# Another order of the steps on every engine of a software-pipelined graph kernel

## What was changed

```diff
--- before.py
+++ after.py
@@ -62,50 +62,50 @@
 
 
 BANK, OTHER_BANKS = 512, 2
-SPAN, DEPTH = 40.0, 7
+SPAN, DEPTH = 40.0, 6
 POOL_STEPS = {
-    ("V", 0, 0): 23.066, ("SQ", 0, 0): 34.829, ("M", 0, 0): 36.132, ("V", 1, 0): 41.972, ("M", 0, 2): 43.701,
-    ("M", 0, 3): 44.948, ("M", 0, 4): 49.259, ("TP", 0, 0): 50.443, ("M", 0, 1): 52.018, ("TP", 0, 1): 52.859,
-    ("TP", 0, 2): 57.492, ("TP", 0, 3): 58.126, ("M", 1, 0): 60.128, ("SQ", 1, 0): 64.559, ("M", 1, 2): 66.365,
-    ("M", 0, 5): 67.272, ("TP", 1, 0): 67.729, ("M", 0, 6): 68.582, ("TP", 1, 3): 69.222, ("MST", 0, 0): 69.856,
-    ("M", 1, 1): 69.860, ("M", 1, 4): 70.018, ("M", 1, 6): 70.541, ("M", 1, 5): 72.872, ("TP", 1, 2): 73.475,
-    ("M", 1, 3): 73.896, ("TP", 1, 1): 74.221, ("U", 0, 0): 77.963, ("MST", 1, 0): 88.232, ("U", 1, 0): 97.410,
-    ("HT", 0, 0): 118.649, ("M1", 0, 0): 122.361, ("M2", 0, 0): 124.785, ("MSG", 0, 0): 128.435,
-    ("GB", 0, 0): 131.516, ("GA", 0, 0): 134.179,
+    ("V", 0, 0): 5.722, ("SQ", 0, 0): 10.441, ("M", 0, 0): 11.416, ("V", 1, 0): 11.785, ("M", 0, 2): 16.676,
+    ("TP", 0, 0): 17.867, ("M", 0, 6): 19.238, ("M", 0, 1): 22.280, ("TP", 0, 1): 22.607, ("M", 0, 5): 23.143,
+    ("M", 1, 0): 25.490, ("M", 0, 4): 28.136, ("M", 0, 3): 30.928, ("TP", 1, 0): 33.248, ("TP", 0, 2): 36.295,
+    ("SQ", 1, 0): 36.676, ("TP", 0, 3): 36.917, ("MST", 0, 0): 37.555, ("TP", 1, 1): 39.824, ("M", 1, 2): 40.202,
+    ("M", 1, 1): 42.906, ("M", 1, 5): 46.564, ("TP", 1, 3): 48.548, ("M", 1, 3): 49.525, ("TP", 1, 2): 50.058,
+    ("M", 1, 4): 53.431, ("U", 0, 0): 53.948, ("M", 1, 6): 55.209, ("MST", 1, 0): 56.003, ("U", 1, 0): 72.424,
+    ("HT", 0, 0): 90.700, ("M1", 0, 0): 91.707, ("M2", 0, 0): 94.952, ("MSG", 0, 0): 98.576, ("GA", 0, 0): 106.577,
+    ("GB", 0, 0): 107.646,
 }
 SELECT_STEPS = {
-    ("SELECT", 0, 0): 52.514, ("SELECT", 0, 1): 55.078, ("SELECT", 0, 2): 59.683, ("SELECT", 0, 3): 64.240,
-    ("SELECT", 0, 4): 67.212, ("SELECT", 0, 5): 68.687, ("SELECT", 0, 6): 70.381, ("SELECT", 0, 7): 74.025,
-    ("SELECT", 0, 8): 76.238, ("SELECT", 0, 9): 79.674, ("SELECT", 0, 10): 82.687, ("SELECT", 0, 11): 85.251,
-    ("SELECT", 0, 12): 89.612,
+    ("SELECT", 0, 0): 23.540, ("SELECT", 0, 1): 27.576, ("SELECT", 0, 2): 28.593, ("SELECT", 0, 3): 34.500,
+    ("SELECT", 0, 4): 36.690, ("SELECT", 0, 5): 42.071, ("SELECT", 0, 6): 47.237, ("SELECT", 0, 7): 50.150,
+    ("SELECT", 0, 8): 51.072, ("SELECT", 0, 9): 52.200, ("SELECT", 0, 10): 55.312, ("SELECT", 0, 11): 58.574,
+    ("SELECT", 0, 12): 59.694,
 }
 ACT_STEPS = {
-    ("FIRST", 0, 0): 52.322, ("STD", 0, 0): 60.042, ("FIRST", 1, 0): 73.443, ("STD", 1, 0): 75.640,
-    ("LOG", 0, 0): 79.784, ("SQH", 0, 0): 105.547, ("NEW", 0, 0): 143.559, ("SQO", 0, 0): 194.749,
+    ("FIRST", 0, 0): 25.357, ("STD", 0, 0): 30.513, ("FIRST", 1, 0): 48.824, ("STD", 1, 0): 50.342,
+    ("LOG", 0, 0): 51.863, ("SQH", 0, 0): 85.322, ("NEW", 0, 0): 114.915, ("SQO", 0, 0): 173.941,
 }
 VECTOR_STEPS = {
-    ("TABLE", 0, 1): 37.260, ("TABLE", 0, 2): 40.078, ("TABLE", 0, 3): 44.427, ("TABLE", 0, 4): 55.073,
-    ("TABLE", 1, 1): 62.355, ("TABLE", 1, 2): 64.003, ("TABLE", 1, 3): 65.692, ("TABLE", 1, 4): 66.756,
-    ("FOLD", 0, 1): 68.472, ("FOLD", 0, 2): 69.239, ("FOLD", 0, 3): 69.828, ("FOLD", 0, 4): 70.642,
-    ("FOLD", 0, 5): 71.487, ("FOLD", 0, 6): 71.993, ("FOLD", 0, 7): 72.132, ("FOLD", 0, 8): 72.134,
-    ("FOLD", 0, 9): 74.610, ("FOLD", 0, 10): 75.506, ("FOLD", 0, 11): 76.158, ("FOLD", 0, 12): 77.619,
-    ("EXT", 0, 0): 79.088, ("EXT", 0, 1): 80.757, ("FOLD", 1, 1): 84.149, ("FOLD", 1, 2): 87.366,
-    ("FOLD", 1, 3): 87.765, ("FOLD", 1, 4): 91.289, ("FOLD", 1, 5): 91.964, ("FOLD", 1, 6): 93.043,
-    ("FOLD", 1, 7): 100.123, ("FOLD", 1, 8): 100.365, ("FOLD", 1, 9): 100.404, ("FOLD", 1, 10): 100.424,
-    ("FOLD", 1, 11): 101.280, ("FOLD", 1, 12): 101.511, ("EXT", 1, 0): 104.763, ("EXT", 1, 1): 106.298,
-    ("VARH", 0, 0): 123.104, ("CENTRE", 0, 0): 180.901, ("CENTRE", 0, 1): 199.076, ("VARO", 0, 0): 211.564,
+    ("TABLE", 0, 1): 0.687, ("TABLE", 0, 2): 10.714, ("TABLE", 0, 3): 12.919, ("TABLE", 0, 4): 13.852,
+    ("TABLE", 1, 1): 14.457, ("TABLE", 1, 2): 20.420, ("TABLE", 1, 3): 22.485, ("FOLD", 0, 1): 25.172,
+    ("FOLD", 0, 2): 25.940, ("TABLE", 1, 4): 28.195, ("FOLD", 0, 3): 30.566, ("FOLD", 0, 4): 31.187,
+    ("FOLD", 0, 5): 31.995, ("FOLD", 0, 6): 32.879, ("FOLD", 0, 7): 33.667, ("FOLD", 0, 8): 35.765,
+    ("FOLD", 0, 9): 36.502, ("FOLD", 0, 10): 36.801, ("FOLD", 0, 11): 38.522, ("FOLD", 0, 12): 40.246,
+    ("EXT", 0, 0): 40.633, ("EXT", 0, 1): 42.654, ("FOLD", 1, 1): 43.615, ("FOLD", 1, 2): 43.967,
+    ("FOLD", 1, 3): 51.513, ("FOLD", 1, 4): 53.735, ("FOLD", 1, 5): 55.005, ("FOLD", 1, 6): 55.478,
+    ("FOLD", 1, 7): 55.781, ("FOLD", 1, 8): 57.472, ("FOLD", 1, 9): 58.812, ("FOLD", 1, 10): 58.928,
+    ("FOLD", 1, 11): 59.654, ("FOLD", 1, 12): 61.874, ("EXT", 1, 0): 62.525, ("EXT", 1, 1): 70.357,
+    ("VARH", 0, 0): 78.795, ("CENTRE", 0, 0): 150.474, ("CENTRE", 0, 1): 172.114, ("VARO", 0, 0): 175.289,
 }
...
 PE_STEPS = POOL_STEPS | SELECT_STEPS
 PAIRS = range(0, NPAIR + DEPTH)
```

More of the change, by code:

```diff
@@ L97 @@
+    ("FOLD", 1, 3): 51.513, ("FOLD", 1, 4): 53.735, ("FOLD", 1, 5): 55.005, ("FOLD", 1, 6): 55.478,
+    ("FOLD", 1, 7): 55.781, ("FOLD", 1, 8): 57.472, ("FOLD", 1, 9): 58.812, ("FOLD", 1, 10): 58.928,
+    ("FOLD", 1, 11): 59.654, ("FOLD", 1, 12): 61.874, ("EXT", 1, 0): 62.525, ("EXT", 1, 1): 70.357,
+    ("VARH", 0, 0): 78.795, ("CENTRE", 0, 0): 150.474, ("CENTRE", 0, 1): 172.114, ("VARO", 0, 0): 175.289,
 }
 GPSIMD_STEPS = {
-    ("NARROW", 0, 0): 0.439, ("NARROW", 1, 0): 28.226, ("STAT", 0, 0): 33.962, ("STAT", 0, 1): 56.137,
@@ L100 @@
[L100 to L104, removed]
+    ("NARROW", 0, 0): 2.916, ("NARROW", 1, 0): 22.308, ("STAT", 0, 0): 26.191, ("STAT", 0, 1): 31.714,
@@ L105 @@
+    ("STAT", 1, 0): 47.982, ("STAT", 1, 1): 53.057, ("RATT", 0, 0): 58.676, ("AMP", 0, 0): 79.701,
+    ("ATT", 0, 0): 79.790, ("YPART", 0, 0): 82.483, ("YH", 0, 0): 83.144, ("ROOTH", 0, 0): 95.058,
+    ("H", 0, 0): 95.927, ("M2R", 0, 0): 104.270, ("M2R", 0, 1): 104.996, ("RH", 0, 0): 111.506,
+    ("NARG", 0, 0): 118.334, ("MINUS", 0, 0): 131.259, ("PLUS", 0, 0): 132.082, ("ZPART", 0, 0): 138.566,
+    ("YO", 0, 0): 148.560, ("ROOTO", 0, 0): 187.164, ("OUT", 0, 0): 188.836,
 }
 SYNC_STEPS = {
-    ("LOAD_X", 0, 0): 50.551, ("LOAD_ADJ", 0, 0): 52.325, ("LOAD_X", 1, 0): 56.584, ("LOAD_ADJ", 1, 0): 61.717,
@@ L108 @@
-    ("STORE", 0, 0): 281.099,
+    ("LOAD_X", 0, 0): 13.568, ("LOAD_ADJ", 0, 0): 34.193, ("LOAD_ADJ", 1, 0): 44.705, ("LOAD_X", 1, 0): 52.827,
+    ("STORE", 0, 0): 252.251,
 }
```

## The computation

```python
s1, s2   = einsum(adj, h_mod), einsum(adj, h_mod * h_mod)     # mean, std
mx, mn   = max(where(adj, h_mod, -1e9), 2), min(where(adj, h_mod, 1e9), 2)
m_all    = concat([m, m * log_deg / 4.86, m * 4.86 / log_deg])
x        = layernorm(x + concat([x, m_all]) @ W_post + b_post)
msg      = relu(adj @ relu(relu(x @ W1 + b1) @ W2 + b2))
r, z, n  = sigmoid(.), sigmoid(.), tanh(i_n + r * h_n)        # GRU on (msg, x)
out      = layernorm(x + (1 - z) * n + z * x)
```

## Where the time went without the edit

| | |
|---|---|
| time, median of 3 (lowest to highest) | 712.49 us (712.02 to 712.8) |
| profiled execution: time, span | 707.14 us, 705.2 us |
| TensorE matmul busy | 623.3 us (88%) |
| VectorE busy | 595.4 us (84%) |
| ScalarE busy | 474.8 us (67%) |
| GpSimd busy | 371.8 us (53%) |
| granted TensorE clock, mean | 0.978 |
| chain that ended last | PE 66%, DVE 22%, ACT 5%, issue 4%, POOL 2% |
| fold on VectorE, `ext <- main_ps` (L858) | 384 of 1224 ns, 469.9 us |
| table load of ScalarE (listed at L668) | 30 of 1283 ns, 38.5 us |

### Its profile

How to read it: one execution, slowest core, us unless ns; L and a number is a source line. 1 busy time by engine, 2 the same in 40 slices (tenths; PEclk the granted TensorE clock), 3 DMA queues, 4 the chain that set the end, 5 groups by cost and what they waited for, 6 DMA issues and landing times.

```text
span 705.2 us, 16569 instructions
## 1 busy us (share of the span) xinstructions
PE 623.3 (88%) x5831; PEld 433.9 (62%) x5831; DVE 595.4 (84%) x687; ACT 474.8 (67%) x944; POOL 371.8 (53%) x676
## 2 busy tenths in 40 slices
PE   4888999999999999999999999999999999998841
PEld 3566666667666666766666676666666666665520
DVE  5889899889898998989899898989988898989700
ACT  2664668777776877777676867777686777867411
POOL 3242536465465556645565665546465654645454
PEclk9999999999999999999999999999999999999956
DMA  3100000000100001010100000010010101000001
GB/s 92 39 21 20 17 4 20 20 20 21 27 20 19 9 21 28 20 27 21 27 2 20 27 21 27 20 29 19 1 27 21 27 21 27 1 9 2 8 0 22
DMA packets 22345, 14.61 MB, mean 21 GB/s; under 512 B 11768, under 2 KB 22138, under 8 KB 22266
## 3 DMA queue, kind: packets, MB, share of 16 engines
q1 hardware_dynamic: 20902, 13.26, 7.0%
q10 hardware_dynamic: 1364, 0.30, 0.2%
HBM read 11.46 MB, written 2.10 MB: 19 GB/s over the span
## 4 chain that ended last, share of the span: by engine, by line
PE 66%; DVE 22%; ACT 5%; issue 4%; POOL 2%; ACTq 1%; DVEq 0%; POOLq 0%
PE main_ps L499 25%; DVE ext L858 21%; PE pool_ps L478 6%; PE pool_ps L490 5%; PE pool_ps L588 4%; PE pool_ps L539 4%; PE pool_ps L574 4%; PE pool_ps L448 3%; PE pool_ps L541 3%; PE pool_ps L540 3%; PE pool_ps L554 2%; PE pool_ps L561 2%; PE pool_ps L468 1%; ACT onehot L704 1%; PE pool_ps L548 1%
## 5 line engine op out<-in xcount | busy, mean ns | idle before, releaser
L858 DVE TENSOR_TENSOR ext<-main_ps,ext 128x1024 f32<-128x1024 f32 x384 | 469.9, 1224 | 62.0 <-PE main_ps L499 50.0
L499 PE MATMUL main_ps<-onehot,tab_t 32*128 32x256 f32 x3328 | 243.6, 403 | 15.4 <-DVE ext L858 11.4
L499 PEld LDWEIGHTS main_ps<-onehot,tab_t 32*128 32x128 f32 x3328 | 149.6, 184 | 79.3 <-DVE ext L858 42.4
L704 ACT ACTIVATE onehot<-pool_ps,mbias 128x512 f32<-128x512 f32 (+1 forms) x224 | 143.1, 654 | 37.2 <-PE pool_ps L490 36.9
L478 PE MATMUL pool_ps<-ident,table 128*128 128x128 f32 x416 | 72.7, 288 | 20.8 <-ACT n_parts L747 10.9
L490 PE MATMUL pool_ps<-adjt_all,match 128*128 128x256 bf16 x448 | 83.5, 279 | 8.5 <-ACT onehot L704 3.9
L655 ACT ACTIVATE tab_t<-pool_ps 128x512 f32<-128x512 f32 (+1 forms) x128 | 65.8, 521 | 35.2 <-PE pool_ps L478 35.1
L478 PEld LDWEIGHTS pool_ps<-ident,table 128*128 128x128 f32 x416 | 46.2, 141 | 54.7 <-ACT onehot L704 19.0
L870 DVE TENSOR_TENSOR table<-table,c_val 128x104 f32<-128x104 f32 (+3 forms) x128 | 75.0, 586 | 5.2 <-ACT c_val L655 4.5
L490 PEld LDWEIGHTS pool_ps<-adjt_all,match 128*128 128x128 bf16 x448 | 30.2, 98 | 50.1 <-issue 20.7
L1133 POOL TENSOR_TENSOR r_h<-n_parts,rz 128x256 f32<-128x256 f32 x16 | 11.8, 739 | 83.9 <-ACT n_parts L747 83.9
(11 more groups left out here) (131 smaller groups left out, 995.5 us busy)
## 6 DMA issues: line engine op xcount, KB each, us to landing
adj_f<-in_adj_tr SPq DMA_DIRECT2D x32, 256.0 KB, 3.0
x_t<-in_x_tr SPq DMA_DIRECT2D x32, 64.0 KB, 2.1
out<-y_out SPq DMA_DIRECT2D x16, 128.0 KB, 2.9
match<-in_match SPq DMA_DIRECT2D x1, 448.0 KB, 4.5
w_ext<-in_w_post ACTq DMA_DIRECT2D x2, 48.0 KB
w_ms<-in_w_post ACTq DMA_DIRECT2D x2, 48.0 KB
ident<-in_ident SPq DMA_DIRECT2D x1, 64.0 KB
w_sum<-in_w_post ACTq DMA_DIRECT2D x1, 48.0 KB
```

The source lines that it names most:

```text
L499: return pe.matmul(main_ps[:, at:at + N], tab_t[b][rows, i * P:(i + 1) * P], onehot[i // 2][rows, t * N:(t + 1) * N], start=True, stop=True)
L704: act.activation(onehot[d][:, 0:n], pool_ps[:, c:c + n], ACT.Relu, bias=mbias[:]).then_inc(emptied, 1)
L858: dve.tensor_tensor(ext[b][:], main_ps[:, c:c + 2 * BANK], ext[b][:], ALU.max).then_inc(folded, 1)
```

## Timing with the edit

Faster: a run takes 0.51% less time than it did.

| | before | after |
|---|---|---|
| median of 20 runs | 708.5 us | 706.24 us |
| ratio to before, 95% interval | | 0.9949 (0.9932 to 0.9967) |
| profiled span | 705.2 us | 703.5 us |
| one pair in the middle | 40.57 us | 40.34 us |
| TensorE, VectorE busy | 623.3, 595.4 us | 627.0, 610.2 us |

A forecast was written before the change was run, and what follows sets the result against it. TensorE's 38.3 us of work in a 40.59 us pair capped the gain at about 2.3 us. Up to 1.42 us hidden, less about 0.7 us new waiting, nets 0.7 us a pair, about 11 us in 16 pairs: 702 us, 692 to 716.

The forecast's parts named there:

- The gates: TensorE's idle time before the table transpose, behind the sigmoid's table load: 0.77 us a pair, forecast to be hidden.
- The post product (U): TensorE's idle time after the second graph's post product, until ScalarE empties that bank: 0.65 us, forecast to be hidden.
- the crowd of square root and logarithm: Both, each with a table load, stand close together on ScalarE: about 0.7 us of new waiting a pair expected.
- It also spreads VectorE's table steps among folds: A further advantage claimed for the new order on VectorE; no size of its own was given.
- Fill and drain: Start and end of the kernel: should change little, as the instructions and their dependences are the same.
- The sum: Net gain over the whole kernel: 0.7 us a pair, about 11 us in 16 pairs, giving 702 us.
- a crowd on ScalarE: Strongest opposing case: ScalarE holds up two shared banks by 2 us a pair, giving 721 us; chance of slower 0.23.

## Review

### Why the prediction was right in direction and three times too large

The main cause of the outcome: TensorE no longer waits for the banks of the gates and of the post product, 1.03 us a pair, but 0.8 us of it is lost again, mostly because in the new order VectorE's steps with two SBUF inputs run into GpSimd's steps. The pair, the time between two graph pairs in the middle of the run, went from 40.57 to 40.34 us. With seven GpSimd steps cut to one column of 64 the new order takes 39.41 us a pair, while the old order with the same cut stays at 40.59: without these meetings the new order would have been worth over a microsecond a pair.

- The gates. The prediction put the exposed table load of the sigmoid at 0.77 us a pair, hidden behind a selection and the other gates. Right in the trace: TensorE's wait there was 0.81 us and is gone. A run does not isolate it: with the second gates and the match that follows put back ahead of the selection, TensorE waited 0.62 us there again, but the pair grew by 2.33 us, as VectorE then ran dry.
- The post product (U). The prediction took 0.65 us of idle TensorE from the chain of waits. Wrong in size: a table transpose (four matmuls) ran in that gap, off the chain, and TensorE was idle 0.22 us. A gap between two pieces of the chain is not idle time of the engine; its timeline has to be read.
- ScalarE. The prediction allowed 0.7 us a pair of new waits, at the crowd of square root and logarithm. The new waits for ScalarE are 0.25 us a pair net, and none stands at that crowd; the largest, 0.38 us, comes from the tanh's table load ahead of a transpose. Moving the tanh alone took the pair to 39.44 us.
- VectorE. This is the step that failed: "It also spreads VectorE's table steps among folds" stood there as an advantage, with no cost against it. In the old order the table steps and the maxima behind the folds (`ext_h`, `ext_r`) stood nearly all in pauses of GpSimd; in the new one some of them met GpSimd's steps, `ext_r` grew from 418 to 920 ns in the mean, and TensorE's waits for VectorE rose from 0.24 to 0.70 us a pair. Cutting only two GpSimd steps, `h` and `z_part`, to one column gave 0.61 us a pair back.
- Fill and drain. "Should change little" held at the start (0.68 us earlier) but not at the end: the last two starts of `h`, a GpSimd step that comes once a pair, lie 2.4 us further apart, as much as ten pairs win. The traces show part of it: in the middle `h` starts 19.98 us behind the second graph's post product in the old order and 14.30 in the new, in the last pair, which runs alone, 9.41 and 8.79, so the old order had more to shed there. It was not tested.
- The sum. 0.7 us a pair over 16 pairs, 11 us, was forecast, from 712.49 us. 0.23 us over 14 pairs, 3.25 us, came, less 1.6 us net at the two ends: 1.7 us between the profiled spans. The medians of 20 runs lie 2.26 us apart, and the ratio gives 3.6 us, of which a part is the clock. That 706.24 us lies in the range is partly luck: the three runs of before that the forecast started from were 4 us above the median of 20 (708.5 us), and the range allowed for a crowd on ScalarE where there was none.

The two causes of the loss, the meetings and the tanh's table load, are not separate sums. The tanh moved alone won 0.90 us a pair, the seven steps cut alone 0.93, both together 0.90. With the tanh moved, the first graph's VectorE steps no longer met GpSimd's, and of the other meetings that of the second graph's `ext_r` (0.95 us) was left. With the steps cut, the meetings were gone and the tanh's wait of 0.4 us stayed. With both, the tanh's load held up the post product's bank by 0.38 us instead. So either change pays back the 0.8 us; which limit is then left in the pair was read from the traces and not tested further.

### What to carry to other kernels

When only the order of instructions changes, their durations need not stay: here `ext_r` went from 418 to 920 ns. List VectorE's steps with two inputs in SBUF and GpSimd's steps that read SBUF, and check where they fall beside each other, before counting a spread as a gain. A busy time that rises with the same instructions was the sign of such meetings here. Where the engines' lists wait for each other in a ring, a delay of 0.4 us can shift all that follows: here single waits did not add up (0.90 and 0.93 us gave 0.90 together), so a wait read from one trace is a guess at what its removal wins.

### What the runs showed of the hardware

Time in which a step of VectorE is held up is listed as busy: 595.4 us became 610.2 with the same 687 instructions. The folds (one input in PSUM) never showed it: 1224 ns in the mean before, 1222 after.

TensorE's granted clock in the last, serial stage of the kernel after, by stretch:

```profile
660.00:665.00 5.00, 3.90 (x32) 2.45 (x30) 4.70 (x5) 2.66 (x5) 0.00 (x0) 1.00 0.15 30
665.00:670.00 5.00, 2.19 (x12) 1.93 (x12) 0.75 (x2) 1.22 (x4) 2.94 (x5) 0.96 0.00 0
670.00:675.00 5.00, 0.00 (x0) 0.00 (x0) 1.04 (x2) 0.42 (x1) 4.43 (x8) 0.50 0.00 0
675.00:680.00 5.00, 3.36 (x8) 1.19 (x8) 0.01 (x1) 1.58 (x3) 0.72 (x2) 0.50 0.00 0
```

It is at 2.4 GHz until TensorE has fallen idle (the last post product ends at 667.8 us) and at 1.2 GHz when it next has work, at 675.18 us: the message products there (L554) take 1.96 us for two in place of 1.07 in the middle of the run. At 687 us the last gates take their usual 0.60 us again. In the kernel before the clock fell earlier, while the last post product ran (0.78 in the mean from 665 to 670 us; its last products took 0.85 us for two in place of 0.49). In both kernels that product stood behind a wait of 1.7 us, so what decides the moment can't be read here. The mean clock of whole runs of the kernel before lay between 0.969 and 0.983, and the time with it: 712.3 to 713.32 us at 0.969, 706.39 to 707.06 at 0.981. What lowered it in the longer runs can't be seen, as there is no trace of one.
